# Attention with a second set of scores, keys on partitions, in place of turned probabilities; stages of four sequences on one clock

## What was changed

After the row maxima are known for the 16 heads of a block of queries, VectorE turns them (split in two bf16 parts) into the tile shift_b. TensorE then forms the scores a second time with keys on partitions, adds the negated maxima by a matmul with a constant selection matrix SEL, and the mask by another. ScalarE makes one exp per bank, which writes the turned probabilities directly. The transposes of the probabilities and the copies of the turned banks go. The values get 32 columns for each head, of which the 17th is one, so that the row sums come out of the product with the values; the product fills 512 columns instead of 256, is copied by ScalarE and turned back by four transposes. The banks of the first scores are released by the maxima. The iterations become one clock: sequences start 24 half-steps apart, and each piece stands at its own half-step from the start of its sequence. QT has two buffers, the values are prepared for all sequences by GpSimd during the experts, and the addition of b2 is a piece of its own.

```diff
+PERIOD = 24
 AT = {
...
+    "q_combine": -16,
+    "q_root": -15,
+    "q_norm": -14,
+    "q_part0": -13,
+    "q_rest1": -12,
+    "q_part1": -11,
+    "q_rest2": -10,
+    "q_part2": -9,
+    "q_turn0": -8,
+    "q_copy0": -8,
+    "q_turn1": 1,
+    "q_copy1": 2,
...
+    "shift0": 7,
+    "shift1": 23,
+    "turned0": 11,
+    "turned1": 25,
+    "pv0": 14,
+    "pv1": 27,
+    "o_copy0": 18,
+    "o_turn0": 19,
+    "o_add0": 20,
+    "o_copy1": 35,
+    "o_turn1": 36,
+    "o_add1": 37,
+
+    "acts": 43,
+    "h_stats": 49,
+    "h_root": 49,
+    "h_rstd": 51,
+    "h_norm": 51,
+    "h_sq": 54,
+    "h_largest": 55,
+    "h_quant": 57,
+
+    "h_turn": 59,
+    "h_turned": 59,
+    "down": 62,
+    "finish": 63,
 }
+
+X3 = {"stats": 0, "root": 0, "quant": 1, "turn": 3, "turned": 3, "up": 4, "inner": 4}
+X3_FROM = (37, 37, 37, 26, 37)
+LAST = PERIOD * (BATCH - 1) + 64
...
-        QT = take(TPB * HEADS * P, BF16)
...
+        VA = [take(TPB * HEADS * VCOLS) for _ in range(BATCH)]
+        SEL = take(HEADS * P, BF16)
+        head_of = take(HEADS, BF16)
+        own_block = take(4, BF16)
...
+        QT = [take(TPB * HEADS * P, BF16) for _ in range(2)]
...
+        hbs = [w.rearrange("p (j n) -> p j n", j=TPB) for w in (w1f, w1f, w1f, yg)]
...
+            pool.wait_ge(sem("y_done"), VALUE_FREE)
+            made = sem("values_made")
...
+            pool.tensor_copy(SEL.rearrange("p (h q) -> p h q", h=HEADS),
+                             head_of.unsqueeze(2).to_broadcast([P, HEADS, P])).then_inc(made, 1)
+            for b in range(BATCH):
+                vb = VA[b].rearrange("p (r c) -> p r c", c=VCOLS)
+                pool.memset(vb[:, :, HD:HD + 1], 1.0).then_inc(made, 1)
+                pool.tensor_copy(vb[:, :, 0:HD], ctx_c[:, b * TPB * D:(b + 1) * TPB * D]
+                                 .rearrange("p (r d) -> p r d", d=HD)).then_inc(made, 1)
...
             def scores(b, u):
...
                 if b * U + u >= 2:
+                    pe.wait_ge(sem("snm_ready"), b * U + u - 1)
+                for i, h in enumerate(heads):
+                    o = bank[u % 2][:, i * nk:(i + 1) * nk]
+                    pe.matmul(o, queries(b, qt, h), KT[b][0:SROWS, h * SEQ:h * SEQ + nk], start=True, stop=False)
+                    ins = pe.matmul(o[:, qt * P:nk], ident_b[:], mask_b[:], start=False, stop=True)
+                ins.then_inc(sem("scores_ready"), 1)
+
+            def turned_scores(b, u):
+
+                qt, heads = UNITS[u]
+                if b == 0 and u == 0:
+                    pe.wait_ge(sem("values_made"), VALUES_MADE)
+                if u in (0, 4):
+                    pe.wait_ge(sem("shift_ready"), b * TPB + qt + 1)
+                if b * U + u >= 2:
                     pe.wait_ge(sem("exp_done"), b * U + u - 1)
                 for i, h in enumerate(heads):
-                    o = bank[u % 2][:, i * nk:(i + 1) * nk]
-                    pe.matmul(o, QT[0:SROWS, (qt * HEADS + h) * P:(qt * HEADS + h + 1) * P],
-                              KT[b][0:SROWS, h * SEQ:h * SEQ + nk], start=True, stop=False)
-                    ins = pe.matmul(o[:, qt * P:nk], ident_b[:], mask_b[:], start=False, stop=True)
-                ins.then_inc(sem("scores_ready"), 1)
-
-            def turn_probs(b, u):
+                    for kt in range(qt + 1):
+                        n = i * (qt + 1) + kt
+                        o = bank[2 + u % 2][:, n * P:(n + 1) * P]
+                        pe.matmul(o, KT[b][0:SROWS, h * SEQ + kt * P:h * SEQ + (kt + 1) * P], queries(b, qt, h),
+                                  start=True, stop=False)
+                        ins = pe.matmul(o, SEL[:, h * P:(h + 1) * P], shift_b[:, qt, :], start=False, stop=(kt < qt))
+                        if kt == qt:
+                            ins = pe.matmul(o, mask_b[:], ident_b[:], start=False, stop=True)
+                ins.then_inc(sem("sT_ready"), 1)
+
+            def weigh_values(b, u):
+
+                qt, heads = UNITS[u]
                 pe.wait_ge(sem("exp_done"), b * U + u + 1)
-                if b * U + u >= 2:
-                    pe.wait_ge(*copied(b if u >= 2 else b - 1, (u - 2) % U))
-                for i in range(4):
-                    ins = pe.transpose(bank[2 + u % 2][:, i * P:(i + 1) * P], Pb[u % 2][:, i * P:(i + 1) * P],
-                                       ident_f[:])
-                ins.then_inc(sem("pT_ready"), 1)
-
-            def weigh_values(b, u):
-                qt, heads = UNITS[u]
-                pe.wait_ge(*copied(b, u))
-                if u == 0:
-                    pe.wait_ge(sem("v_ready"), 2 * (b + 1))
                 if u in (0, 4) and b * TPB + qt >= 1:
-                    pe.wait_ge(sem("oT_copied"), TPB * b + qt)
+                    pe.wait_ge(sem("o_read"), TPB * b + qt)
                 for i, h in enumerate(heads):
                     for kt in range(qt + 1):
-                        r = 32 * ((h // 2) % 4)
-                        v = (VE if h % 2 == 0 else VO)
-                        c = kt * D + (h // 2) * 2 * HD
+                        r = 32 * (h % 4)
                         n = i * (qt + 1) + kt
-                        ins = pe.matmul(bank[4][r:r + 32, (h // 8) * P:(h // 8 + 1) * P],
-                                        v[:, c:c + 2 * HD], PTb[u % 2][:, n * P:(n + 1) * P],
-                                        start=(h % 2 == 0 and kt == 0), stop=(h % 2 == 1 and kt == qt),
-                                        tile_position=(0, r))
+                        c = (kt * HEADS + h) * VCOLS
+                        ins = pe.matmul(bank[4][r:r + 32, (h // 4) * P:(h // 4 + 1) * P],
+                                        VA[b][:, c:c + VCOLS], PTb[u % 4][:, n * P:(n + 1) * P],
+                                        start=(kt == 0), stop=(kt == qt), tile_position=(0, r))
                 ins.then_inc(sem("pv_done"), 1)
 
             def turn_back(b, qt):
                 pe.wait_ge(sem("oT_copied"), TPB * b + qt + 1)
-                if qt == 1 and b < BATCH - 1:
-                    pe.wait_ge(sem("qT_copied1"), 2 * (b + 2))
-                if qt == 0 and b >= 1:
-                    pe.wait_ge(sem("x3qT_copied"), b)
-                for k in range(KB):
-                    ins = pe.transpose(bank[7 - qt][:, k * P:(k + 1) * P], oTs[:, k * P:(k + 1) * P], ident_f[:])
+                for k in range(4):
+                    ins = pe.transpose(bank[4][:, k * P:(k + 1) * P], oTs[:, k * P:(k + 1) * P], ident_f[:])
...
             def exps(b, u):
-                qt, heads = UNITS[u]
-                nk = (qt + 1) * P
-                act.wait_ge(sem("snm_ready"), b * U + u + 1)
-                if b * U + u >= 2:
-                    act.wait_ge(sem("pT_ready"), b * U + u - 1)
-                for i, h in enumerate(heads):
-                    c = qt * HEADS + h
-                    ins = act.activation(Pb[u % 2][:, i * nk:(i + 1) * nk], bank[u % 2][:, i * nk:(i + 1) * nk],
-                                         ACT.Exp, bias=snm[:, c:c + 1], scale=1.0,
-                                         accum_out=ssum[:, c:c + 1])
-                ins.then_inc(sem("exp_done"), 1)
-
-            def copy_probs(b, u):
-                act.wait_ge(sem("pT_ready"), b * U + u + 1)
-                if b * U + u >= 2:
-                    act.wait_ge(sem("pv_done"), b * U + u - 1)
-                act.copy(PTb[u % 2], bank[2 + u % 2][:]).then_inc(copied(b, u)[0], 1)
+
+                act.wait_ge(sem("sT_ready"), b * U + u + 1)
+                if b * U + u >= 4:
+                    act.wait_ge(sem("pv_done"), b * U + u - 3)
+                act.activation(PTb[u % 4], bank[2 + u % 2][:], ACT.Exp).then_inc(sem("exp_done"), 1)
+
+            def copy_out(b, qt):
+                act.wait_ge(sem("pv_done"), b * U + LAST_OF[qt])
+                if b * TPB + qt >= 1:
+                    act.wait_ge(sem("o_ready"), b * TPB + qt)
+                act.copy(oTs, bank[4][:]).then_inc(sem("oT_copied"), 1)
...
-            def copy_probs(b, u):
-                dve.wait_ge(sem("pT_ready"), b * U + u + 1)
-                if b * U + u >= 2:
-                    dve.wait_ge(sem("pv_done"), b * U + u - 1)
-                dve.tensor_copy(PTb[u % 2], bank[2 + u % 2][:]).then_inc(copied(b, u)[0], 1)
-
-            def copy_out(b, qt):
-                dve.wait_ge(sem("pv_done"), b * U + (4 if qt == 0 else U))
-                if TPB * b + qt >= 1:
-                    dve.wait_ge(sem("o_ready"), TPB * b + qt)
-                dve.tensor_copy(oTs, bank[4][:, 0:D]).then_inc(sem("oT_copied"), 1)
+            def shift(b, qt):
+
+                dve.wait_ge(sem("snm_ready"), b * U + LAST_OF[qt])
+                m = snm[:, qt * HEADS:(qt + 1) * HEADS]
+                then(dve.tensor_copy(ms[:, qt, 0:HEADS], m))
+                then(dve.tensor_tensor(ms[:, qt, HEADS:2 * HEADS], m, ms[:, qt, 0:HEADS], ALU.subtract))
+                then(dve.transpose(msT[:, qt, :], ms[:, qt, :]))
```

(197 more changed lines are left out.)

304 lines of the change are left out of this document (79 added, 225 removed).

## The computation

```python
def _mha(q, k, v):                       # 16 heads, hd = 16
    scores = einsum('bhqd,bhkd->bhqk', qh, kh) / sqrt(hd)
    scores = where(causal, scores, -10000.0)
    out = einsum('bhqk,bhkd->bhqd', softmax(scores, axis=-1), vh)
def _L1_ffn_ref(x, w1, b1, ln_g, ln_b, w2, b2):
    h = silu(bitlinear158(x, w1, b1))    # act_quant(rms_norm(x)) times a ternary weight
    h = gelu(h, approximate=False)
    h = layer_norm(h, ln_g, ln_b)
    return bitlinear158(h, w2, b2)
x = x + _mha(layernorm(x), ctx, ctx)
x = x + _L1_ffn_ref(layernorm(x), w1, b1, g, lb, w2, b2)
```

## Where the time went without the edit

| | us |
|---|---|
| median of 3 runs | 472.98 |
| lowest, highest | 472.48, 475.44 |
| span of the profiled execution | 472.4 |
| TensorE busy | 276.2 (58%) |
| VectorE busy | 325.0 (69%) |
| ScalarE busy | 211.9 (45%) |
| GpSimd busy | 163.9 (35%) |

### Profiler output for the unedited kernel

How to read it: one execution, slowest core, us unless ns; L and a number is a source line. 1 busy time by engine, 2 the same in 40 slices (tenths; PEclk the granted TensorE clock), 3 DMA queues, 4 the chain that set the end, 5 groups by cost and what they waited for, 6 DMA issues and landing times. The chain is left out here.

```text
span 472.4 us, 7206 instructions
## 1 busy us (share of the span) xinstructions
PE 276.2 (58%) x2015; PEld 213.6 (45%) x2020; DVE 325.0 (69%) x900; ACT 211.9 (45%) x604; POOL 163.9 (35%) x170
## 2 busy tenths in 40 slices
PE   0115315206899999990267868577848885727204
PEld 0003213205688888870245645356635663515102
DVE  4679898501445667990466768688978797598585
ACT  1331311303333356330263755865595658552751
POOL 2223286770009044004358059052832300050050
PEclk9999999999989999996559888777887589767656
DMA  7999996228995684436120011000300000000000
GB/s 262 386 313 307 274 351 193 78 100 246 273 274 160 174 269 130 118 93 210 42 65 25 3 45 46 0 2 17 96 0 1 1 2 24 0 0 1 24 0 22
DMA packets 43876, 54.64 MB, mean 116 GB/s; under 512 B 3776, under 2 KB 40896, under 8 KB 43840
## 3 DMA queue, kind: packets, MB, share of 16 engines
q1 hardware_dynamic: 40768, 45.82, 32.5%
q0 software_dynamic: 3072, 8.39, 5.6%
HBM read 36.37 MB, written 17.83 MB: 115 GB/s over the span
## 5 line engine op out<-in xcount | busy, mean ns | idle before, releaser
L1102 ACT ACTIVATE arena<-bank,snm 128x128 f32<-128x128 f32 (+1 forms) x128 | 52.3, 422 | 35.5 <-DVE snm L1588 35.0
L864 PE MATMUL bank<-arena 128*32 128x128 f32 x384 | 53.2, 317 | 16.2 <-DVE arena L1595 9.7
L722 PE MATMUL bank<-arena,xeT 128*96 128x192 f32 (+1 forms) x256 | 54.4, 336 | 0.0
L847 PE MATMUL bank<-ident_f,arena 128*128 128x128 f32 x192 | 38.1, 334 | 27.3 <-ACT arena L1102 27.2
L864 PEld LDWEIGHTS bank<-arena 128*32 128x32 f32 x384 | 36.7, 126 | 30.1 <-DVE arena L1595 12.0
L544 POOL DMA_INDIRECT arena<-expert_rows,slot x32 | 32.4, 1012 | 46.0 <-issue 36.0
L587 POOL TENSOR_TENSOR arena<-arena 128x1024 f32<-128x1024 f32 x4 | 12.9, 3236 | 99.4 <-ACT arena L1203 99.4
L1415 DVE TENSOR_TENSOR he<-sg,bank 96x96 f32<-96x96 f32 x64 | 15.8, 247 | 45.6 <-ACT sg L1042 45.3
L1588 DVE TENSOR_REDUCE snm<-bank 128x2 f32<-128x512 f32 (+1 forms) x48 | 33.0, 688 | 16.8 <-PE bank L839 15.9
L1036 ACT COPY xeT<-bank 128x192 f32<-128x192 f32 x64 | 20.4, 318 | 49.7 <-PE bank L713 49.2
L847 PEld LDWEIGHTS bank<-ident_f,arena 128*128 128x128 f32 x192 | 26.3, 172 | 33.4 <-ACT arena L1102 32.3
(11 more groups left out here) (234 smaller groups left out, 696.0 us busy)
## 6 DMA issues: line engine op xcount, KB each, us to landing
arena<-in_L_ffn_gate_up_proj SPq DMA_DIRECT2D x6, 1536.0 KB, 17.6
slot_rows<-zero SPq DMA_DIRECT2D x4, 1536.0 KB, 13.5
xe<-slot_rows SPq DMA_DIRECT2D x64, 96.0 KB, 3.0
expert_rows<-ye SPq DMA_DIRECT2D x64, 96.0 KB, 1.9
arena<-in_L_ffn_down_proj SPq DMA_DIRECT2D x6, 768.0 KB, 17.2
arena<-in_L_ffn_gate_up_proj SPq DMA_DIRECT2D x4, 768.0 KB, 6.2
arena<-in_ctx SPq DMA_DIRECT2D x2, 1024.0 KB, 7.6
arena<-in_L_ffn_w SPq DMA_DIRECT2D x4, 512.0 KB, 5.4
```

The source lines that it names most:

```text
L722: ins = pe.matmul(bank[2 + u % 2][0:SLOTS, 0:2 * INTER], xeT[:, u % 2, k * SLOTS:(k + 1) * SLOTS], arena[:, bass.ds(e * EW + k * 2 * INTER ...
L847: ins = pe.transpose(bank[2 + u % 2][:, i * P:(i + 1) * P], Pb[u % 2][:, i * P:(i + 1) * P], ident_f[:])
L864: ins = pe.matmul(bank[4][r:r + 32, (h // 8) * P:(h // 8 + 1) * P], v[:, c:c + 2 * HD], PTb[u % 2][:, n * P:(n + 1) * P], start=(h % 2 == ...
L1102: ins = act.activation(Pb[u % 2][:, i * nk:(i + 1) * nk], bank[u % 2][:, i * nk:(i + 1) * nk], ACT.Exp, bias=snm[:, c:c + 1], scale=1.0, a ...
```

## A guess before measuring

VectorE was taken to bound the two last stages, busy 43.0 of 51 us in the third sequence's iteration, coupled in chains with ScalarE and TensorE. The sum was 473 - 2 - 14 - 6 - 1 = 450 us, range 434 to 465.

## On the chip

Slower: a run takes 3.4% more time than it did.

| | before | after |
|---|---|---|
| median, us | 474.21 (4 runs) | 492.55 (4 runs: 489.04 to 493.58) |
| ratio to before | | 1.034, 95% interval 1.030 to 1.039 |
| span of the profiled execution | 472.4 | 490.7 |
| TensorE, VectorE, ScalarE busy | 276.2, 325.0, 211.9 | 277.2, 316.7, 182.6 |

The groups of the page of the kernel after that answer to the earlier trace rows: one exp per bank, no copy of a turned bank, and three matmul lines for the second scores.

What follows compares the result with a forecast made beforehand.

Steps and rivals of the forecast that it cites:

- the start: Time before the first maxima: not shortened much, as the second sequence needs GpSimd's combine; 2 us less.
- the second and third: Stretches of the second and third sequences: about 44 us each instead of 51, 14 us less in all.
- the last sequence: Last attention stretch of 56 us: same VectorE saving, but second scores follow its maxima; about 6 us less.
- the tail: The 39 us at the end: unchanged but for one us less.
- The saved work: VectorE, per sequence: copies of turned banks and product go, two turns of maxima at 0.8 us come; net about -4.5 us.
- ScalarE's saving: ScalarE's exps, per sequence: twelve over whole banks, about 0.6 us each, give back some 6 us.
- The exps' wait of 35 us for the maxima: ScalarE waiting on VectorE's maxima, 35 us in all: has slack now, with half a sequence between.
- TensorE's added work as no bound: TensorE, per sequence: 128 small matmuls, about 8 us, hardly more than the 48 transposes that go.
- The step that failed first: Second and third sequences: saved work taken off their stretches, about 44 us instead of 51, 14 us in all.
- The step that was worst in size: Last attention stretch of 56 us: loses the same VectorE work, nothing behind its second scores; about 6 us less.
- The rival that was written down: TensorE becomes the bound; later second pass adds 2 us a sequence, 4 us to the last: about 481 us; slower 0.06.

## Afterwards

### Why the kernel got slower, and why a gain of 23 us was forecast

**The main cause.** The kernel got slower by 16 to 18 us because the new program order makes the four in-order engines wait on pieces of another sequence: VectorE's idle time in the attention and feed-forward rose from 54 to 80 us, while its work fell from 182 to 170. With nothing but the places of the feed-forward's pieces moved by one or two half-steps, the kernel took 476.7 us instead of 492.6, a ratio of 1.005 to before instead of 1.034, and VectorE's idle time fell to 63 us. That is 14 us of the 16 that the ratios show. Some 3 us more may be GpSimd's preparation of the values during the experts: moved behind the gathers, it gave a ratio of 1.029, an amount within the noise of the times, though the trace shows the attention beginning 6 us earlier. The two were not run together, so it is not shown that they add up, and the kernel before was not run with its own pieces moved.

The order explains the loss, and not why the gain didn't come. By stretches, the forecast and the measured change (after minus before) were: the start, 2 us earlier and 5 later; the first stretch, no term and one us longer; the second and third, 14 us less together and 3 less; the last sequence, 6 us less and 16 more; the tail, one us less and the same. With the pieces moved they were 3 later, one more, 9 less, 8 more and one less. The second and third stretches then gave two thirds of what was forecast, and the last sequence took it back.

**The saved work, forecast at 4.5 us of VectorE a sequence: right in kind, too high in size.** It was 12 us in all, 3 a sequence. The four instructions that turn the maxima of a block of queries take 0.85 us undisturbed, where 0.8 was estimated, but eight such turns took 10.8 us: a small VectorE instruction was at times held up beside GpSimd's work. The first of a turn took 2.16 us instead of 0.17 and ended at 296.2 us together with a GpSimd instruction of 1.90 us. ScalarE's saving was 7 us a sequence (141 to 112 us in all), where 6 was forecast. The exps' wait of 35 us for the maxima was taken to have slack now; in its place they waited 29.8 us for TensorE's second scores.

**TensorE's added work as no bound: right for the whole kernel.** Its busy time was 148 us over these stretches in both kernels, and with 80 of the 128 added matmuls of a sequence left out the ratio was 1.026 instead of 1.034, a gain of 4 us. Only with the feed-forward left out, in the last sequence's second pass, did TensorE set the pace.

**The step that failed first: the second and third sequences' stretches of 51 us become 44, by subtracting saved work.** They became 47 and 52 us. The first of the two had 11 us less VectorE work, not 4.5, and shrank by only 4; the second had 4.5 us less and did not shrink. In a chain that passes through four in-order engines, a stretch is as long as its waits make it; the forecast kept the old waits and put the saved work straight into the time. It read the pieces' half-steps in the diff only for their length and not for what would stand in front of what. The turning of the normalised rows on TensorE stood two half-steps behind their quantisation on VectorE, three in the kernel before, with scores and second scores of the next sequence behind it: TensorE waited 16.4 us for these rows, 6.3 in the kernel before, and 2.5 when the pieces were moved.

**The step that was worst in size: the last stretch 6 us shorter.** This is the stretch from the last sequence's first maxima to its last addition to x. It was 16 us longer (73 instead of 57). The forecast took its VectorE work to fall by 4.5 us; it rose by 8, since the attention of a sequence now stays 37 half-steps and the feed-forward behind it slipped by half its length into the next stretch. The last stretch took over what the second one had lost. The forecast had also seen that the second scores follow the maxima "with nothing behind them", and gave that no price of its own. With the feed-forward left out its price shows: the last stretch was 42 us with the new attention and 30 with the old. With the pieces moved, the whole kernel's last stretch was 65 us, still 8 over that of before; how much of these 8 is the second pass and how much the feed-forward's work that came down is open.

**The start, forecast 2 us earlier: it came 5 us later.** A VectorE instruction of 0.7 us took 3.74 us while GpSimd made four fills of 3.60 us together, and the experts ended 4 us later. That GpSimd's preparation could reach VectorE was not considered at all. The Trainium skill, "SBUF — State Buffer", section "SBUF: two separate sides", says that VectorE in its two-port modes and GpSimd take turns on a shared pair of ports, and that the loser is blocked. The trace agrees in that VectorE was blocked, 3.74 us beside the fills against 0.68 us with the fills moved; it does not show the instruction's mode. With the fills moved, the first maxima came at 234.2 us, 1.5 us ahead of the kernel before. So without this term the forecast of 2 us was near.

**The rival that was written down** (481 us: TensorE becomes the bound, and the new order with its later second pass makes each sequence 2 us longer and the last one 4) had the right side, and was right to name the new order and the last sequence. Its size was too small there (16 us), the middle stretches were not longer (4 us less and one more), and TensorE was the wrong engine.

### What to carry to other kernels

When a change moves pieces between iterations of a software pipeline, subtracting the saved work is not a forecast: write down, for each in-order engine, what stands directly behind each long wait, and count in which stretch each sequence's work now falls. A consumer should stand so far behind its producer on another engine that independent work can pass ahead of it; here one or two half-steps were worth 14 us. And the last element of a pipeline pays its whole latency, so a second pass that needs a finished first one is charged there.

### What was not expected of the hardware

A VectorE instruction was held for the whole of four GpSimd fills in a row, 3.74 us against 0.68 us alone, not only for one of about 0.9 us. In all five kernels that made the values during the experts an instruction of 3.7 us was there; in the two of the old attention, and with the fills moved, there was none. With 80 matmuls of a sequence left out the mean granted clock fell from 0.83 to 0.80 of full speed and a matmul of the second scores took 268 ns instead of 256, which took back part of the saving; with the pieces moved and the same work, the clock rose to 0.85.
